# Two GRU recurrences with the hidden state as the stationary operand, and layer 1's feed-forward in split parts

## What was changed

- `gru_inputs` goes. Before each step TensorE fills one bank: the biases of all gates, by a product of depth 3 with a bfloat16 split of them, and x W_ih for the step's 64 tokens.
- The state, 64 columns, is the stationary operand. The gates are split in two halves of their features; half 0 goes to PSUM partitions 0 to 63, half 1 to 64 to 127. A step is 4 products of 384 columns (2 depths x 2 halves) instead of 12 of 64. The new state comes out batch by feature (`rows`), so TensorE turns it and ScalarE copies it out of PSUM.
- The three staircases all run in `phase_ffn1_weights`, between the layers. GpSimd has no work there.
- Layer 1's feed-forward takes its activations as a high and a low part in a one-pass format, in chunks of 4 steps by 128 hidden features, 256 columns a product. ScalarE rounds the high part, VectorE takes the difference.
- The rounds are unrolled; layer 1's recurrence weights load during layer 0, and layer 2's expert weights during its mixer.

```diff
-    def pe(eng, step, q):
-        at = bass.ds(step * B, B)
-        wait(eng, s.r_sig, done + step)
-        nc.tensor.matmul(R[:, 0:W], m.ident, m.giT[:, 0:2, at], start=True, stop=False)
...
-        for to, g0, summed in ((R, 0, s.r_mm), (Nn, 4, s.n_mm), (Z, 2, s.z_mm)):
-            for g in range(2):
-                for k in range(KD):
-                    last = nc.tensor.matmul(to[:, g * B:(g + 1) * B], m.whh[:, k, (g0 + g) * P:(g0 + g + 1) * P],
-                                            h[:, k, :], start=False, stop=g == 1 and k == KD - 1)
+    def pe_fill(eng, step):
+        wait(eng, s.n_summed, done + step)
+        for c0 in range(KD):
+            nc.tensor.matmul(A[half(c0), :], m.ones16[0:3, 0:B], bias[:, c0, :, :], start=True, stop=False)
+        for k in range(KD):
+            for c0 in range(KD):
+                nc.tensor.matmul(A[half(c0), 0:3 * P], xT[:, k, step * B:(step + 1) * B], wih[:, k, c0, :, :],
+                                 start=False, stop=False)
+    def pe_turn(eng, step):
+        eng.wait_ge(s.h_rows, done + step + 1)
+        nc.tensor.transpose(TURN[:, 0:P], rows, m.ident).then_inc(s.h_turned, 1)
+    def pe_step(eng, step):
...
+        for k in range(KD):
+            for c0 in range(KD):
+                last = nc.tensor.matmul(A[half(c0), P:4 * P], h[:, k, :], whh[:, k, c0, :, :], start=False, stop=k == KD - 1)
+        last.then_inc(s.mm, 1)
+    def act_turned(eng, step):
+        eng.wait_ge(s.h_turned, done + step + 1)
+        nc.scalar.activation(slot(step), TURN[:, 0:P].rearrange("p (k b) -> p k b", k=KD), ACT.Copy).then_inc(s.h_ready, 1)
+    def act(eng, step):
+        eng.wait_ge(s.mm, done + step + 1)
+        nc.scalar.activation(rz, A[:, RZ_AT], ACT.Sigmoid).then_inc(s.rz_sig, 1)
+        eng.wait_ge(s.rz_sig, done + step + 1)
+        nc.scalar.activation(zc, z, ACT.Identity, bias=m.ones[:, 0:1], scale=-1.0).then_inc(s.z_rest, 1)
+        eng.wait_ge(s.n_summed, done + step + 1)
+        nc.scalar.activation(n, t, ACT.Tanh).then_inc(s.n_tanh, 1)
+    def dve(eng, step):
+        before = rows if step else m.cond_tok
+        eng.wait_ge(s.rz_sig, done + step + 1)
+        nc.vector.tensor_tensor(t, A[:, HN_AT], r, ALU.mult).then_inc(s.n_gated, 1)
+        eng.wait_ge(s.n_gated, done + step + 1)
+        nc.vector.tensor_tensor(t, t, A[:, IN_AT], ALU.add).then_inc(s.n_summed, 1)
+        nc.vector.tensor_tensor(zh, z, before, ALU.mult).then_inc(s.z_times, 1)
+        eng.wait_ge(s.z_rest, done + step + 1)
+        eng.wait_ge(s.n_tanh, done + step + 1)
+        nc.vector.tensor_tensor(e, n, zc, ALU.mult).then_inc(s.n_times, 1)
...
+        nc.vector.tensor_tensor(rows, zh, e, ALU.add).then_inc(s.h_rows, 1)
...
     def pe_round(g, p):
         if works(g):
-            gru.pe(pe, g * 2, 2 * p)
+            gru.pe_step(pe, g * 2)
...
         if works(g - 2):
             pe.wait_ge(s.hqT_copied, g - 1)
             pe_gate_up(g, p, 0)
+        if works(g):
+            gru.pe_fill(pe, g * 2 + 1)
+            gru.pe_turn(pe, g * 2)
         if works(g - 5):
             pe.wait_ge(s.x1_done, g - 4)
...
     def act_round(g, p):
         act = nc.scalar
+        if works(g - 1):
+            gru.act_turned(act, g * 2 - 1)
         if works(g):
             gru.act(act, g * 2)
...
             nc.scalar.activation(hidT[p].rearrange("p a b -> p (a b)"), HID16[:, 0:F0], ACT.Copy).then_inc(s.hidT_copied, 1)
         if works(g):
+            gru.act_turned(act, g * 2)
             gru.act(act, g * 2 + 1)
...
-            pe_up(g, p, 1)
-        if works(g - 2):
-            for k in range(KD):
-                for a in range(F1C):
-                    last = nc.tensor.matmul(X[:, k * P:(k + 1) * P], m.w3T[:, a, k * P:(k + 1) * P], gate[p][:, a, :],
-                                            start=a == 0, stop=a == F1C - 1)
+    def pe_up(pe, i):
+        b, a = i // F1C, i % F1C
...
+        for j in range(2):
+            for k in range(KD):
+                for part in (h_high, h_low):
+                    last = nc.tensor.matmul(GU[i % 3][:, j * W:(j + 1) * W], m.w1T[j][:, k, at:at + P], part[b % 2][:, k, :],
+                                            start=k == 0 and part is h_high, stop=k == KD - 1 and part is h_low)
+            for t in range(LAST + 1):
+                todo = list(items(t))
+                if t < T:
+                    gru.pe_step(pe, t)
+                    pe_items(pe, todo[:1])
+                    if t + 1 < T:
+                        gru.pe_fill(pe, t + 1)
+                    gru.pe_turn(pe, t)
+                    pe_items(pe, todo[1:])
+                else:
+                    pe_items(pe, todo)
...
-        gru_inputs(nc, m, 0, m.xb, m.ld_gru0, 32, lambda dve: nf4_staircase(nc, m, dve, (2,)),
-                   lambda sp: nf4_w3_by_rows(nc, m, sp))
-        phase_layer0(nc, m, m.xa)
-        layer1_buffers(nc, m, w)
-        gru_inputs(nc, m, 1, m.xa, m.ld_gru1, 32, lambda dve: nf4_staircase(nc, m, dve, (0, 1)), lambda sp: None)
+        phase_layer0(nc, m, w, m.xa)
+        layer1_buffers(nc, m)
         phase_ffn1_weights(nc, m, w)
```

More of the change, by code:

```diff
@@ L53 @@
 ADA_W = ZONE + 14000
-MIX2 = ARENA - 1100
+MIX2 = TAIL_AT - 1100
 WL3 = ZONE + 5144
+STEPS1 = 4
+PIECES = 6
+PIECES_AT = ZONE + 16000
 class Names:
@@ L125, in phase_setup @@
     c = carver(m.arena, ZONE)
-    m.giT = c(G3, N)
+    m.gate_bias = [c(KD, 4, P, dtype=BF16, parts=3) for _ in range(2)]
+    m.after_bias = c.place[0]
     m.xtok = c(NSUB, D)
-    m.wih = c(KD, 3 * D)
-    m.whh = c(KD, 3 * D)
+    m.wih = [c(KD, 3 * D)]
+    m.whh = [c(KD, 3 * D)]
     m.x1_rows = [c(D) for _ in range(2)]
@@ L135, in phase_setup @@
     x0T = m.x0T
-    t = carver(m.arena, ZONE)
-    wg = t(2 * F0 // P, D)
+    u = carver(m.arena, m.zone_after_setup)
+    wg = u(2 * F0 // P, D)
+    wgq = u(2 * F0 // P, D, dtype=BF16)
+    wdq = u(KD, F0, dtype=BF16)
+    t = carver(m.arena, m.nf4.end)
     wd = t(KD, F0)
-    wgq = t(2 * F0 // P, D, dtype=BF16)
-    wdq = t(KD, F0, dtype=BF16)
+    assert t.place[0] <= ZONE
     rounded = carver(m.arena, XA)(2 * F0 // P * D)
-    u = carver(m.arena, m.zone_after_setup)
+    t = carver(m.arena, m.nf4.level_at)
+    b_ih, b_hh = ([t(3 * D, parts=3) for _ in range(2)] for _ in range(2))
+    b_full = t(KD, 4, P, parts=3)
+    spare = m.ada.rearrange("p a b -> p (a b)")[0:3, :]
+    b_high = spare[:, 0:KD * 2 * P].bitcast(BF16).rearrange("p (c g n) -> p c g n", c=KD, g=4)
+    b_mask = spare[:, KD * 2 * P:KD * 2 * P + 2]
+    assert t.place[0] <= m.nf4.level_end
     cond = u(D, parts=B)
@@ L265, in _ @@
         def _(dve):
+            dve.wait_ge(ident_done, 1)
+            nc.vector.tensor_scalar(b_mask[:, 0:1], m.ident[0:3, 0:1], 1.0, None, ALU.subtract).then_inc(gb, 1)
+            nc.vector.tensor_scalar(b_mask[:, 1:2], m.ident[0:3, 2:3], -1.0, None, ALU.mult).then_inc(gb, 1)
+            dve.wait_ge(ld_gb, 64)
+            count = 2
+            for j in range(2):
+                gates = lambda v: v.rearrange("p (g c n) -> p c g n", g=3, c=KD)
+                ih, hh = gates(b_ih[j]), gates(b_hh[j])
+                nc.vector.tensor_tensor(b_full[:, :, 1, :], ih[:, :, 0, :], hh[:, :, 0, :], ALU.add).then_inc(gb, 1)
+                nc.vector.tensor_copy(b_full[:, :, 0, :], ih[:, :, 2, :]).then_inc(gb, 1)
+                nc.vector.tensor_copy(b_full[:, :, 3, :], hh[:, :, 2, :]).then_inc(gb, 1)
+                nc.vector.tensor_tensor(b_full[:, :, 2, :], ih[:, :, 1, :], hh[:, :, 1, :], ALU.add).then_inc(gb, 1)
+                count += 4
+                for i in range(2):
+                    dve.wait_ge(gb, count)
+                    nc.vector.tensor_copy(b_high, b_full).then_inc(gb, 1)
+                    dve.wait_ge(gb, count + 1)
+                    nc.vector.scalar_tensor_tensor(b_full, b_high, b_mask[:, i:i + 1], b_full, ALU.mult, ALU.add).then_inc(gb, 1)
+                    count += 2
+                dve.wait_ge(gb, count)
+                nc.vector.tensor_copy(m.gate_bias[j], b_full).then_inc(m.gate_bias_ready, 1)
+                dve.wait_ge(m.gate_bias_ready, j + 1)
             for j in range(0, 8, 2):
@@ L345, in gru_parts @@
-def gru_parts(nc, m, layer, c):
+def gru_parts(nc, m, layer, c, xT):
     done = T * layer
     s = Names()
-    (s.r_mm, s.n_mm, s.z_mm, s.r_sig, s.z_sig, s.n_tanh, s.n_gated, s.n_summed, s.h_minus_n, s.z_times, s.h_ready) = (
+    (s.mm, s.rz_sig, s.z_rest, s.n_tanh, s.n_gated, s.n_summed, s.z_times, s.n_times, s.h_rows, s.h_turned, s.h_ready) = (
         m.sem("gru_" + k) for k in (
-            "r_mm", "n_mm", "z_mm", "r_sig", "z_sig", "n_tanh", "n_gated", "n_summed", "h_minus_n",
-            "z_times", "h_ready"))
+            "mm", "rz_sig", "z_rest", "n_tanh", "n_gated", "n_summed", "z_times", "n_times", "h_rows",
+            "h_turned", "h_ready"))
@@ L354, in gru_parts @@
     s.h = [c(KD, 2 * B) for _ in range(2)]
-    r, z, n, t, d, e = (c(KD * B) for _ in range(6))
```

(226 more changed lines are left out.)

137 lines of the change are left out of this document (34 added, 103 removed).

## The program it belongs to

```python
def cell(h, x):                                   # h [64, 256], 32 steps
    gi = x @ W_ih + b_ih                          # W_ih, W_hh [256, 768], float32
    gh = h @ W_hh + b_hh
    i_r, i_z, i_n = jnp.split(gi, 3, axis=-1)
    h_r, h_z, h_n = jnp.split(gh, 3, axis=-1)
    r = jax.nn.sigmoid(i_r + h_r)
    z = jax.nn.sigmoid(i_z + h_z)
    n = jnp.tanh(i_n + r * h_n)
    h_new = (1.0 - z) * n + z * h
    return (h_new, h_new)

x = x + _L0_ffn_ref(_L0_cond_ref(...), ...)       # 8-bit activations, ternary weights, hidden width 1024
x = x + _L1_ffn_ref(_L1_cond_ref(...), ...)       # silu(h w1) * (h w2) @ w3, width 704, weights through NF4
x = x + _L2_ffn_ref(_L2_cond_ref(...), ...)       # untouched
x = x + _L3_ffn_ref(_L3_cond_ref(...), ...)       # untouched
```

## Where the time went without the edit

| what | value |
| --- | --- |
| median of 3 runs | 2253.25 us |
| the profiled execution, its span | 2253.3 us, 2251.6 us |
| TensorE, VectorE, ScalarE busy over the span | 1917.1, 1234.7, 701.6 us |
| mean granted TensorE clock | 0.917 |
| first input product of layer 0 | 66.6 us |
| last output of layer 0's feed-forward, first recurrent product of layer 1 | about 319, 385.6 us |
| 200 to 300 us (layer 0): TensorE, VectorE, ScalarE busy, clock | 89.30, 84.47, 45.27 us, 0.98 |
| 420 to 500 us (layer 1): the same | 80.00, 29.37, 12.83 us, 1.00 |
| 500 to 600 us (layer 1): the same | 100.00, 36.89, 14.34 us, 1.00 |
| 390 to 400 us: TensorE busy, clock | 10.00 us, 0.50 |
| last feed-forward product of layer 1 | 633.7 us |

### Profiler output for the unedited kernel

One profiled execution on the slowest core, in us unless ns is written; L12 is line 12 of the kernel. 1 busy time (PEld: TensorE's weight loads), 2 busy tenths in 40 slices (PEclk: granted clock), 3 DMA queues, 4 the chain that ended last, 5 costly groups with the idle time before them and its releaser, 6 DMA issues. The chain is left out here.

```text
span 2251.6 us, 32050 instructions
## 1 busy us (share of the span) xinstructions
PE 1917.1 (85%) x11196; PEld 1496.5 (66%) x11212; DVE 1234.7 (55%) x2664; ACT 701.6 (31%) x1624; POOL 66.6 (3%) x84
## 2 busy tenths in 40 slices
PE   1899967999957899999779999999979952999992
PEld 1487734999935678777557666666634442999991
DVE  5678878333346667667677666666653231333332
ACT  1334432111111344344334343444423211322320
POOL 0000000000000000000000000000000014000005
PEclk7899978899976899999989999999999966999996
DMA  5000001400000512111300000000024013111103
GB/s 143 13 1 0 0 28 37 115 0 0 0 28 0 171 38 66 38 47 52 118 15 1 1 1 1 0 0 1 1 92 169 0 54 109 33 36 34 33 31 117
DMA packets 64639, 91.41 MB, mean 41 GB/s; under 512 B 4789, under 2 KB 43707, under 8 KB 64286
## 3 DMA queue, kind: packets, MB, share of 16 engines
q1 hardware_dynamic: 61138, 81.83, 11.9%
q0 software_dynamic: 3072, 8.39, 1.1%
q10 hardware_dynamic: 348, 0.15, 0.0%
HBM read 73.34 MB, written 17.02 MB: 40 GB/s over the span
## 5 line engine op out<-in xcount | busy, mean ns | idle before, releaser
L1037 PE MATMUL bank<-tail_parts 128*128 128x512 f32 x2592 | 621.8, 398 | 47.9 <-DVE tail_parts L1444 17.2
L1037 PEld LDWEIGHTS bank<-tail_parts 128*128 128x128 f32 x2592 | 486.7, 191 | 162.7 <-issue 46.6
L1028 ACT ACTIVATE tail_parts<-arena 128x512 fp32r<-128x512 f32 (+1 forms) x241 | 125.3, 554 | 178.5 <-DVE arena L1459 139.6
L2306 ACT ACTIVATE arena<-bank,arena 128x128 f32<-128x128 f32 x312 | 88.9, 368 | 208.1 <-PE bank L2280 107.1
L2280 PE MATMUL bank<-arena,tail_experts 128*128 128x128 f32 x1248 | 145.7, 275 | 0.0
L2280 PEld LDWEIGHTS bank<-arena,tail_experts 128*128 128x128 f32 x1248 | 142.5, 192 | 0.1
L1661 PE MATMUL bank<-arena 128*128 128x512 f32 x256 | 124.5, 612 | 8.6 <-DVE arena L1806 8.6
L1735 ACT ACTIVATE arena<-bank 32x128 f32<-32x128 f32 x256 | 68.5, 268 | 162.8 <-PE bank L1687 158.1
L2330 DVE COPY tail_experts<-arena 128x2048 f32 x39 | 47.9, 1227 | 107.4 <-PE bank L2280 107.3
L1721 ACT ACTIVATE arena<-bank,arena 128x512 f32<-128x512 f32 x128 | 87.7, 688 | 56.1 <-PE bank L1037 50.7
L382 PE MATMUL bank<-arena 128*128 128x64 f32 x792 | 96.4, 280 | 6.3 <-DVE arena L408 6.3
(11 more groups left out here) (326 smaller groups left out, 2784.2 us busy)
## 6 DMA issues: line engine op xcount, KB each, us to landing
arena<-router_weights SPq DMA_DIRECT2D x32, 512.0 KB, 4.9
arena<-in_L_ffn_W_dram SPq DMA_DIRECT2D x16, 512.0 KB, 11.0
arena<-in_L_ffn_W_dram SPq DMA_DIRECT2D x8, 1024.0 KB, 12.9
arena<-in_L_cond_qkv_w_dram SPq DMA_DIRECT2D x1, 6144.0 KB, 24.3
slot_inputs<-arena SPq DMA_DIRECT2D x2, 2496.0 KB, 18.2
arena<-slot_inputs SPq DMA_DIRECT2D x39, 128.0 KB, 2.0
slot_outputs<-arena SPq DMA_DIRECT2D x39, 128.0 KB, 1.7
arena<-in_x_dram SPq DMA_DIRECT2D x2, 1024.0 KB, 10.2
```

Source lines behind the costliest of these rows:

```text
L1028: return nc.scalar.activation(high, x, ACT.Copy) if by_act else nc.vector.tensor_copy(high, x)
L1037: last = nc.tensor.matmul(to, w(a, k), x(b, k), start=start and k == 0 and i == 0, stop=stop and k == chunks - 1 and i == 2)
L2306: nc.scalar.activation(to[:, a, :], of[:, a * P:(a + 1) * P], ACT.Gelu, bias=m.biasB[:, bass.ds(e * HC + (at + a), 1)]).then_inc(out, 1)
```

## Measured

The edit saved 1.6% of the run time.

| | before | after |
| --- | --- | --- |
| median | 2252.83 us (2250.41 to 2255.72, 4 runs) | 2217.56 us (2213.49 to 2219.53, 4 runs) |
| ratio | | 0.9841, 95% interval 0.9821 to 0.986 |
| profiled execution, span | 2251.6 us | 2211.8 us |

What follows compares the result with a forecast made beforehand. The prediction took TensorE to bound layer 1's recurrence but not layer 0's, where VectorE ran almost without a gap. Its terms, -44 + 24 + 22 - 30 = -28 us, gave 2223 us, range 2185 to 2262.

Steps and rivals of the forecast that it cites:

- -44 for layer 0's input products: Before layer 0: the input products go as a stage of their own, 87.3/2, about 44 us less.
- +24 between the layers: Between the layers: three staircases, 85 us in all, where 66 us lay before; with the transposes behind them, 24 us more.
- +22 in layer 0: Layer 0: rounds 1.1 us longer, +18 us over 16 rounds, and some 4 us for a cold clock at the start.
- -30 in layer 1: Layer 1: hidden products about halve, chain and TensorE both come to about 6 us a step; 248 us becomes 218.
- The column halves run together: Recurrent products on TensorE: 1.4 us a step if both column halves run together, 2.7 in series, down from 2.9.
- 6.9 and 5.8 us: Layer 0: the two parts of a two-step round, 1.1 us more in all, with ScalarE's copy behind a 1.03 us eviction.
- +18 over 16 rounds, and some 4: Layer 0: 1.1 us more a round makes 18 us over 16 rounds; some 4 us for a cold clock at the start.
- about 6 us a step against 6.95: Layer 1's recurrence: chain and TensorE both come to about 6 us a step, where a step took 6.95 before.
- 248 becomes 218, -30: Layer 1's whole stage: about 6 us a step with a tail of 20 us, so 30 us less.
- about halve: Layer 1's hidden products on TensorE, 94.4 us before, would about halve as one-pass products.

## Afterwards

### Why the prediction was right

The forecast of 2223 us, 2185 to 2262, missed the 2217.56 by 5 us. The kernel is faster because two things fall away, the stage of input products in front of layer 0 (44.6 us) and a good third of the time that layer 1's hidden products cost TensorE (the stage is 39.7 us shorter), and two smaller ones come in, the third staircase between the layers (25.7 us) and longer steps and rounds in layer 0 (19.2 us). The forecast's sum was -44 for layer 0's input products, +24 between the layers, +22 in layer 0 and -30 in layer 1, together -28. The traces show -44.6, +25.7, +19.2 and -39.7, together -39.8 with the other stages. That is for the profiled execution, the shortest of four; the median moved by -35.

- **The column halves run together.** The prediction took this from 16 short passes in the attention that took 0.69 us where 0.91 would be needed in series. It holds for the wide products: the eight passes of a step take 1.51 us, and 2.79 when both gate halves are put on the same 64 output partitions, close to the 2.73 that they need in series at the 455 ns of a 512-column pass. That kernel took 2396 us, 142 more than the one before the change. So all of the gain hangs on it. The fill (biases and x W_ih), the step (h W_hh) and the turn (the new state transposed) together cost TensorE about 3.6 us a step (1.84, 1.51 and 0.26), where h W_hh and the copies of the gate inputs alone had cost some 3.5 (2.79 and 0.67): x W_ih has come in at next to no cost there. The Trainium skill, TensorE: Matmul & The Clock Gate, "Part 3: Packing small matmuls — row/col tiling", says that small products on different column groups run concurrently, and gives 2.38 times for three products of 32 stationary columns; here two of 64 gave 1.85 times.
- **The stage of input products.** Its 44.6 us are gone from the front of layer 0. Inside the steps the x W_ih products are not quite free. In a step of layer 0 the fill ran from 205.44 to 207.28 us; the new state was ready at 206.45, and the turn, behind the fill in TensorE's order, started at 207.21. So 1.0 us of the fill lay beside ScalarE's and VectorE's work, and for 0.8 us the step's chain waited for it; the steps with no feed-forward beside them show the same 0.8. No run put the turn ahead of the last input products. Over the 32 steps of layer 0 it could give at most some 24 us, by an estimate from that 0.76.
- **The staircases.** In layer 1 they had had the input products beside them, in layer 0 as well. Moved between the layers they stand alone: the stage takes 90.5 us, and from 300 to 380 us VectorE is 98% busy and TensorE 4%. With one of the three left out the stage took 63.7 us, and the kernel 2189 us (one run). This is the largest part given back.
- **Layer 0's order.** The prediction read from the diff that ScalarE's copy of the turned state stands behind a 1.03 us eviction whose transposes come after the turn, and gave the halves of a round 6.9 and 5.8 us; they took 7.30 and 5.55. With that copy alone moved ahead of the evictions the kernel took 2203.7 us and layer 0 212.7 us instead of 228.8. So 16 of the 19 us lost in layer 0 are this order. The "+18 over 16 rounds, and some 4" came out in sum but not alike in all rounds: the last 23 steps took 13.6 us more, the eight before them 5.2 more (a step with no feed-forward beside it takes 5.12 us where it took 4.17), the first fill and step 3.3 more, and the tail behind the last step 2.8 less, which the prediction did not have.
- **Layer 1: the term that was mis-sized.** The prediction had "about 6 us a step against 6.95", 32 times 0.95, and so "248 becomes 218, -30"; it was 250.5 to 210.8, -39.7. The 6 was right, the 6.95 was not. From the first sigmoid of layer 1 to the last, the kernel before took 226.0 us for 31 steps, 7.29 each; steps of 6.03 and 8.71 us took turns. The kernel after took 183.0 us, 5.90 each: 6.11 in the full stretch, 5.12 at the start. The 218 does not follow from its own parts either: 32 steps of 6 and a tail of 20 are 212. The lines, before (first and last start) and after:

```profile
L388 ACT ACTIVATE tail_recurrent<-bank x32: 277/277/278, 388.8 to 614.8; 128x128 f32<-128x128 f32 x32
```

```profile
393.14 0.38 ACT L403 ACTIVATE arena<-bank 128x256 f32<-128x256 f32 x1 [6.36 <-PE bank L394]
...
576.11 0.39 ACT L403 ACTIVATE arena<-bank 128x256 f32<-128x256 f32 x1 [1.21 <-PE bank L394]
```

- **A part of that is the clock, for which the prediction had no term in layer 1.** The kernel before spent its first 24 us of layer 1, from 385.6 to about 409, at half clock, and two of its steps there took 6.40 us where the like had taken 4.17 in layer 0 at the full clock. After, only the first fill and step did (2.83 and 2.67 us for eight passes, then 1.51 and 1.52). I put the loss at some 8 us before and 3 after, an estimate from these durations. The windows, two of before and the same two of after (length, busy us of TensorE, its weight loads, VectorE, ScalarE and GpSimd, then granted clock, DMA share, GB/s):

```profile
390.00:400.00 10.00, 10.00 (x49) 10.00 (x48) 2.92 (x10) 1.45 (x5) 0.00 (x0) 0.50 1.08 298
400.00:410.00 10.00, 10.00 (x53) 10.00 (x53) 1.46 (x5) 0.86 (x3) 0.00 (x0) 0.56 1.09 303
```

```profile
390.00:400.00 10.00, 7.37 (x33) 2.23 (x33) 2.40 (x9) 2.78 (x8) 0.00 (x0) 0.86 0.01 1
400.00:410.00 10.00, 7.00 (x40) 2.29 (x38) 2.89 (x13) 3.36 (x10) 0.00 (x0) 1.00 0.00 0
```

- **Why layer 1 is shorter.** It was bound by TensorE, and TensorE got less to do: the hidden products went from 94.4 + 45.6 to 56.3 + 32.8 us, 51 less. With them back in two passes, and VectorE's and ScalarE's work on the split left in, the kernel took 2263.7 us, 46 more, and gave back more than the whole gain. Its layer 1 took 258.3 us, more than the 250.5 before the change, so the new form of the recurrence does not shorten this layer by itself; the split does. That the hidden products "about halve" was too much said: a one-pass product of 256 columns took 147 ns for the up products and 171 for the down ones, so they fell by 40% and 28%.

### What to carry to other kernels

Two products of 64 output rows cost nearly one when they go to different halves of the output partitions, which makes a small stationary state with wide moving weights cheaper for TensorE than the reverse (h W_hh 1.51 us against 2.79). The step itself is not shorter for it: with the turn, the copy and the wait for the fill, a step with nothing beside it went from 4.17 to 5.12 us. When an operand of a recurrence comes to pass through another engine, look at that engine's own order: up to 1.6 us behind a foreign eviction in each round cost 16 us here, and one moved line won them back. And work that had stood beside another engine's can cost its full length once that other work is gone: leaving one staircase of three out took 26.8 us off its stage.

### What the runs showed of the hardware

- Eight float32 passes of 384 columns with 64 stationary columns each: 1.51 us on alternating column halves, 2.79 us on one.
- A one-pass product of 256 columns costs more than its share of a wide one: 147 and 171 ns, where layer 2 and 3's one-pass products of 512 columns took 240 ns (622.8 us by 2592). A weight load of 128 columns took TensorE's load side about 129 to 138 ns each (49.6 us by 384, 26.5 by 192), so the loads may be what bounds them at that width; that is argued, as no run varied it alone.
- The clock rose sooner in the kernel after. Both kernels came into layer 1 at half clock: before, TensorE had stood idle for 9.8 us behind the last input product; after, it had been 4% busy for 80 us. Before, with passes of 64 and 128 columns and TensorE full, it stayed at half clock for 24 us; after, with passes of 384 columns and gaps between them, the first step's eight passes took 2.67 us and the second's 1.52. Which difference decides was not tried; the DMA load also differed (298 GB/s against 1 from 390 to 400 us).
